# Key columns written one quarter ahead, and dispatches spread over steps three, four and the drain

### Which function is being tuned?

```python
for t in range(4):
    xc = x_ctx * ent_mask
    x_joint = concat([x_loc, xc, lin(x_loc, w_pl) * lin(xc, w_pc)])
    q = lin(x_joint, w_q)
    k = lin(x_joint, w_k) * lin(cmd[t], w_pk)      # the key factor differs by step and graph
    v = lin(x_joint, w_v) * lin(cmd[t], w_pv)
    # edge scores of four types from q @ w1[i] and k @ w2[i]; leaky; softmax
    message = einsum("bij,bjd->bid", prob, v)
    x_ctx = lin(concat([xc, message]), w_mu)
y = lin(concat([x_loc, x_ctx]), w_cb)              # 4096 tokens x 128
probs = softmax(y @ gate_w.T); top2
hidden = relu(y @ w1[e] + b1[e]); out = hidden @ w2[e] + b2[e]
return x + sum_over_top2(out * prob)
```

### What does the change do?

`step_weights` of the second group's steps three and four is called one quarter earlier, ahead of that quarter's split; the waits in it are those of the quarter that it writes for. The dispatches of the first half, two a quarter over quarters 48 to 63 before, go one a quarter in 48 to 55, two a quarter in 56 to 63, and two in each of the first four quarters of the drain (64 to 67).

```diff
--- before.py
+++ after.py
@@ -23,6 +23,7 @@
 ROW = D + 1
 RING = 16
 EARLY = 24
+FIRST_SENT = (GROUPS * STEPS - 2) * UNITS
 NONE = 2 * KTOP * TOK
 AC = 2 * TYPES
 VW = D + AC
@@ -886,17 +887,31 @@
                 pool.wait_ge(s_st, 2 * i + 2)
                 g.tensor_tensor(part(2), left, part(1), ALU.subtract).then_inc(s_spl, 1)
 
+            def ahead(p, t):
+
+                return p == 1 and isinstance(t, int) and t >= 2
+
+            def sent(i):
+
+                k = i - FIRST_SENT
+                if k < UNITS:
+                    return range(k, k + 1)
+                return range(2 * k - UNITS, min(2 * k - UNITS + 2, HT * KTOP))
+
             def quarter(u, p, t, i):
                 ve, pf, _ = behind(u, p, t, CTX)
-                if entering(i):
+                if entering(i) and not ahead(p, t):
                     step_weights(u, p, t, i, entry(p, t))
+                after = (u + 1, t) if u < UNITS - 1 else (0, t + 1)
+                if ahead(p, after[1]) and after[1] < T:
+                    step_weights(after[0], p, after[1], i + 1, False)
                 if entering(i):
                     split_scores(u, i)
                 if ending(u, p, t, CTX):
                     row_targets(pf * UNITS + ve)
-                if p == 1 and isinstance(t, int) and t >= 2:
-                    for k in range(KTOP):
-                        dispatch(0, (t - 2) * UNITS + u, k)
+                if isinstance(i, int) and i >= FIRST_SENT:
+                    for one in sent(i):
+                        dispatch(0, one // KTOP, one % KTOP)
 
             pool.wait_ge(s_rc[1], 16)
             stages(pool, quarter)
```

### Where does the old version spend its time?

One profiled execution on the slowest core, in us unless ns is written; L12 is line 12 of the kernel. 1 busy time (PEld: TensorE's weight loads), 2 busy tenths in 40 slices (PEclk: granted clock), 3 DMA queues, 4 the chain that ended last, 5 costly groups with the idle time before them and its releaser, 6 DMA issues.

```text
span 576.3 us, 12742 instructions
## 1 busy us (share of the span) xinstructions
PE 464.4 (81%) x3168; PEld 389.5 (68%) x3201; DVE 358.0 (62%) x1055; ACT 306.8 (53%) x1107; POOL 224.6 (39%) x547
## 2 busy tenths in 40 slices
PE   5377899999999998997777788779960799999920
PEld 4256677777778876775555466669960699999920
DVE  4359899999879998996665566364530133333327
ACT  1014567676765665664444345546640366666635
POOL 0323332322222222324555455017777545445420
PEclk9779999999999998998888999979995699999975
DMA  8910000002101100000000000162222232221049
GB/s 260 361 67 18 3 1 1 1 18 59 34 28 33 52 2 2 2 1 19 19 19 29 18 19 24 44 183 76 70 79 71 84 88 66 63 62 56 28 150 295
DMA packets 35115, 36.08 MB, mean 63 GB/s; under 512 B 5097, under 2 KB 31116, under 8 KB 34672
## 3 DMA queue, kind: packets, MB, share of 16 engines
q1 hardware_dynamic: 30080, 21.98, 13.3%
q0 software_dynamic: 4688, 9.23, 4.4%
q10 hardware_dynamic: 288, 4.19, 1.8%
HBM read 24.85 MB, written 11.64 MB: 63 GB/s over the span
## 4 chain that ended last, share of the span: by engine, by line
PE 69%; issue 9%; DVE 6%; DMA 5%; POOL 5%; ACT 2%; SPq 2%; DVEq 0%; POOLq 0%; ACTq 0%
PE ps L474 64%; PE ps L563 2%; POOL expert_inputs L869 2%; DMA rcb<-rcb_d 2%; DMA w2s<-expert_rows 2%; PE ps L672 1%; POOL expert_rows L908 1%; ACT pay L719 1%; PE ps L545 1%; PE ps L592 1%; POOL loc L853 1%; DMA ad<-adj 1%; DVE Kef L1330 1%; DVE sc L1201 1%; PE ps L546 1%
## 5 line engine op out<-in xcount | busy, mean ns | idle before, releaser
L719 ACT ACTIVATE eqn<-ps,b1s 128x128 f32<-128x128 f32 x288 | 82.6, 368 | 50.0 <-PE ps L474 49.1
L1201 DVE TENSOR_REDUCE sc<-ps 128x128 f32<-128x512 f32 x128 | 87.2, 681 | 12.9 <-PE ps L474 6.3
L908 POOL DMA_INDIRECT expert_rows<-eqn,wx x72 | 70.5, 979 | 56.7 <-DVE eqn L1313 44.3
L474 PE MATMUL ps<-wx,xc 128*128 128x136 f32 x256 | 54.4, 295 | 41.1 <-issue 22.9
L869 POOL DMA_INDIRECT expert_inputs<-pay,posi x64 | 65.6, 1025 | 46.3 <-DVE posi L1042 23.5
L1313 DVE TENSOR_TENSOR eqn<-ps,b2s 128x128 f32<-128x128 f32 x72 | 21.0, 292 | 99.6 <-PE ps L474 98.2
L474 PE MATMUL ps<-xt,eqn 128*128 128x128 f32 x576 | 81.3, 286 | 1.6 <-DVE eqn L1283 1.5
L474 PE MATMUL ps<-w2s,eqn 128*128 x576 | 78.2, 280 | 0.8 <-ACT eqn L719 0.7
L474 PEld LDWEIGHTS ps<-wx,xc 128*128 128x128 f32 x256 | 42.6, 195 | 50.1 <-issue 44.4
L882 POOL CAST parts<-vac 128x16 bf16<-128x16 f32 x64 | 12.6, 197 | 162.7 <-DVE vac L1219 162.7
L474 PEld LDWEIGHTS ps<-xt,eqn 128*128 128x128 f32 x576 | 72.7, 198 | 2.8 <-issue 1.9
(11 more groups left out here) (176 smaller groups left out, 900.3 us busy)
## 6 DMA issues: line engine op xcount, KB each, us to landing
wx<-expert_inputs SPq DMA_DIRECT2D x72, 64.5 KB, 1.8
xs<-xT SPq DMA_DIRECT2D x16, 128.0 KB, 2.7
mk<-mask SPq DMA_DIRECT2D x16, 128.0 KB, 3.5
ad<-adj SPq DMA_DIRECT2D x16, 128.0 KB, 3.0
w1s<-w ACTq DMA_DIRECT2D x1, 2048.0 KB, 11.5
w2s<-w ACTq DMA_DIRECT2D x1, 2048.0 KB, 16.7
w1s<-expert_rows SPq DMA_DIRECT2D x4, 512.0 KB, 4.9
w2s<-expert_rows SPq DMA_DIRECT2D x4, 512.0 KB, 8.2
```

The source lines that it names most:

```text
L474: return nc.tensor.matmul(o, l, r, start=start, stop=stop, **k)
L719: return nc.scalar.activation(o, i, f, **k)
L908: g.indirect_dma_start(y_d, bass.IndirectOffsetOnAxis(ap=xgi[ring(i, n)], axis=0), yb[ring(i, n)], None, bounds_check=KTOP * TOK - 1, oob_ ...
L1201: v.tensor_reduce(sc[v_ % 2][:, b, :], ps_s[b][:, :].rearrange("p (r j) -> p j r", r=TYPES), AX.X, ALU.max).then_inc(s_sm, 1)
```

### How fast was the old version?

| | |
|---|---|
| time, median of 3 runs | 577.26 us |
| the profiled execution: its own time, its span | 578.18 us, 576.3 us |
| mean granted TensorE clock of the span | 0.925 |
| busy: PE, DVE, ACT, POOL | 464.4, 358.0, 306.8, 224.6 us |
| first dispatch starts | 261.3 us |
| last dispatch of the first half starts, ends | 358.94, 360.49 us |
| SyncE's first load of expert rows is issued | 362.89 us |
| first transpose of expert rows on TensorE, ScalarE's copy of it | 374.98, 377.47 us |
| first dispatch of the second half | 385.63 us |

### What was expected?

POOL was taken to bound the stretch by order rather than load. Terms of 29.1, 21.8 and 15.5 us sum to 66.4 in place of 96.46, 30 us less; with 0.5 us for the drain, 547.5 us was forecast, range 542 to 554.

### Faster or slower?

Change in run time: -5.6%.

The kernel with the change takes 546.5 us (median, 545.09 to 547.46) against 578.67 us for the kernel before beside it. The ratio is 0.9437, with a 95% interval of 0.9388 to 0.9485. The profiled execution took 545.09 us, with a span of 543.3 us.

What follows compares the result with a forecast made beforehand.

Steps and rivals of the forecast that it cites:

- the loop bound the stretch by order and not by load: Steps three and four, second group: POOL bounds by order, in a closed loop of 6.1 us; early columns open it.
- The sum for the stretch: Fifteen intervals of quarters 48 to 63: 66.4 us in place of 96.46, 30 us less.
- Its first term: Step three, one dispatch a quarter: VectorE and TensorE bound it, 7 x 4.15 = 29.1 us.
- Its last: Last three quarters, which also send the gate rows: 15.5 us, from 15.51 in the first group.
- The mis-sized term: Step four, two dispatches a quarter: 4.1 us of POOL work plus a little for signals, 5 x 4.35 = 21.8 us.
- The engine level with it: Step four: POOL and VectorE were to be about level, at 4.35 us a quarter.
- In step three POOL's work with one dispatch: Step three: POOL needs some 2.9 us a quarter, so VectorE and TensorE bound it.
- For the drain: Drain keeps its 19.6 us; first loaded tile perhaps 1.5 us late, mostly hidden behind ScalarE's first copy; 0.5 us counted.
- The wait between first transpose and copy: End of the drain: ScalarE's first copy already came 2.6 us after the first expert transpose.
- The clock: Granted clock in most windows of the stretch: a mean of 0.86, against 1.00 before it; no separate time given.

### Why was the prediction right, and where its terms were off?

A quarter is one slot of the pipeline; each sends one unit of two graphs into its value products, and quarters 48 to 63 are steps three and four of the second group, beside which POOL dispatches rows of the first group to the experts. The stretch is the time from the value rows of quarter 48 to those of quarter 63, fifteen intervals. The main cause of the gain is that POOL writes a quarter's key columns one quarter earlier, ahead of the dispatches that used to stand between a split of the scores and those columns. Before, each quarter of the stretch was one closed loop: TensorE's value products, VectorE's value rows, POOL's split, two dispatches of 1.3 us each, the key columns, and then the next value products. With the early columns alone and the dispatches left as they were, the kernel took 547.6 us (before: 577.77 beside it), and the stretch from quarter 48 to quarter 63 took 65.24 us for 96.46. With the whole change it took 64.96. The other half of the change, the spreading of the dispatches, took the kernel only to 570.13 us alone. Once the loop is open it is worth 0.3 us in the stretch and 1.1 in the kernel's time, less than executions of one kernel differ by (545.09 to 547.46), so a gain from it is not shown.

- That the loop bound the stretch by order and not by load was right. Of the stretch before, 65.2 us were POOL's own part of the loop, from a split to the end of the key columns, and 31.2 the rest, in which POOL waited for TensorE and VectorE; with only the columns early that wait was gone from eleven of the fifteen quarters. With the whole change TensorE's idle time fell from 21.9 to 1.8 us. Three dispatches a quarter, with the columns ahead, showed where load begins to bind: 5.32 us a quarter, 560.08 us in all.
- The sum for the stretch was 66.4 us in place of 96.46; it took 64.96. Its first term, seven intervals of step three at 4.15 us, 29.1 in all, measured 28.82. Its last, three quarters with gate rows at 15.5 us, measured 15.51.
- The mis-sized term was step four: five intervals of 4.35 us, 21.8 in all, because POOL's 4.1 us of work was given something for signals on top. The intervals from quarter 55 to 60 took 20.63 us, four of them 4.05 or 4.06 and the last 4.42. POOL's work from split to split was 4.04 to 4.05 us with nothing on top. The engine level with it was TensorE, busy 16.26 of the 16.58 us from quarter 56 to 60, and not VectorE, as the prediction had it (14.89). In step three POOL's work with one dispatch was 3.2 to 3.5 us in place of 2.9, which lay in its slack.
- For the drain the prediction counted 0.5 us, as the last rows land later and the first expert tile with them. The loads were issued 10.5 us later after quarter 63's value rows than before, and the first transpose 0.4 us later, but the first up product came 22.65 us after those rows, for 22.75: all of it was hidden behind ScalarE's copy. That step missed by 0.6 us. The wait between first transpose and copy, taken as 2.6 us, was 2.5 (374.98 to 377.47).
- The clock was seen (0.86 in windows of the kernel before) but given no price of its own. The sum allowed for it all the same, since the 4.09 us a quarter that it started from was taken at full clock. TensorE's busy time in the stretch fell by 11.4 us, at a granted clock of 1.00 for 0.91, but little of that was on the loop: TensorE's part of the loop took 1.93 to 1.95 us in eleven quarters and 2.23 to 2.74 in the four in which the granted clock was 0.55 to 0.69, 2.2 us more in all.
- The last 1.4 us of the 33.0 by which the profiled spans differ (576.3 and 543.3) are no part of the mechanism: 0.4 lies ahead of quarter 48, where the kernels differ by two early copies, and 1.0 behind the first up product. The kernel with the early columns alone reached quarter 48 1.7 us later than that with the whole change, over the same code, so such differences come from run to run; where they arise is open.

So 547.5 us was forecast and 546.5 measured, with two misses that both made it faster than the sum, 1.4 us in the stretch and 0.6 in the drain. The terms as written give 547.7 from 577.26, and executions of one kernel differ by over 2 us, so that the time came within 1 us is in part luck. The kernel before, from which the gain is counted, took 578.67 us in the comparison and 577.26 in the times that the forecast started from.

### What carries over to other kernels?

Where an engine has slack by the page and yet another waits for it each round, look for the loop: write down which of its operations wait for this round's data and which do not, and move what the next round waits for ahead of those that are long. Here two copies of 0.2 us moved and 31 us went. Then count the engine's whole work in a round, which is the next limit: 4.05 us with two dispatches was level with TensorE's, and one dispatch more cost 1.3 us a quarter. And price a lowered clock only by the part of the loop that it lengthens: TensorE's busy time fell by 11.4 us, of which 2.2 had been on the loop.

### What did the runs show of the hardware?

- POOL's copies were held while VectorE ran operations with two inputs in SBUF. With the dispatches spread and the columns not early, a copy of 0.20 us took 0.69 beside two such operations (269.36 to 270.05, the second of them ending at 270.01), and the one behind it took 0.19 beside a reduction. In quarters with one dispatch this lay on the loop: seven of eight had a copy of 0.47 to 0.79 us and took 5.23 to 5.36 us, the one without took 4.76. With the columns ahead it lies in POOL's slack. The Trainium skill (SBUF — State Buffer, Who interferes with whom) says that GpSimd and VectorE share a pair of ports as an exclusive lock, that an instruction of VectorE with two SBUF inputs contends with a GpSimd one that reads SBUF, and that a reduction does not on this chip. The trace agrees on which operations held the copy and which did not; the lock itself it does not show.
- TensorE's granted clock fell after its long waits. In the kernel before it was busy 0.87 us from 262 to 265, and from 265 to 268 the clock was 0.54, mostly the lower of its two levels; its waits there were up to 2.1 us ahead of the value products. With three dispatches a quarter and the columns early the waits were up to 1.4 us, and the clock stayed at 1.00 over 53.20 us. TensorE was busy 77% of the time in both stretches (74.56 of 96.46 us and 41.09 of 53.20), but the shares are not alike: the lower clock itself made the first one larger, as the same 408 recorded matmuls took 63.16 us at 1.00. Whether the share or the length of the waits decided is open.
- The low clock cost little where it fell: it added 11.4 us to TensorE's busy time in that stretch and 2.2 us to the time of the loop.
- With the columns early, eight indirect dispatches more in the drain moved the first loads of their rows from 7.5 to 18.0 us behind quarter 63's value rows and the first up product by nothing (22.74 and 22.65 us), as ScalarE's first copy was later than them anyway (22.1 us in both).
